# Fused two-layer decoder: the output transposes of the softmax attentions one slot earlier

## The edit

In both attentions, on TensorE and on VectorE alike, the transposes of the outputs of the batch before and the steps on them are done in slots 10 and 11 in place of 11 and 12. ScalarE's copy to `oT` stays in slot 9, the values products stay in slots 0, 4, 8 and 12, and the calls of `beside` stay where they were.

```diff
                         v.tensor_tensor(qk[:, g, 0, :], qk[:, g, 0, :].bitcast(f32), ps[:, 5, 0:T],
                                         ALU.subtract if causal else ALU.add).then_inc(s(L + "_mrg"), 1)
-                    if k in (11, 12) and p >= 0:
-
-                        t = k - 11
+                    if k in (10, 11) and p >= 0:
+
+                        t = k - 10
                         outputs(p, t)
...
                     if k % HPG == 0 and (group := lagging(k, b, 12)):
                         values(group[0], group[1] // HPG)
-                    if k in (11, 12) and b >= 1:
-                        token_rows(b - 1, k - 11)
+                    if k in (10, 11) and b >= 1:
+                        token_rows(b - 1, k - 10)
```

## What the kernel has to compute

```python
# layer 0, self-attention on layernorm(x), rotary q and k
attn = softmax(q @ k.T / sqrt(8))            # per batch and head, 256 x 256
x = x + (attn @ v).reshape(tokens, 128)
# layer 1, attention of layernorm(x) on ctx, causal, rows with mask != 0 masked whole
scores = where(mask + future != 0, -1e9, q @ k.T / sqrt(8))
x = x + (softmax(scores) @ v).reshape(tokens, 128) @ WO
```

## Where the time went without the edit

| | before |
|---|---|
| time, median of 3 runs | 466.13 us |
| profiled execution | 465.51 us, span 463.8 us |
| TensorE matmul busy | 425.1 us (92%) |
| VectorE busy | 344.5 us (74%) |
| ScalarE busy | 301.6 us (65%) |
| GpSimd busy | 144.8 us (31%) |
| mean granted TensorE clock | 0.974 |
| self-attention slots | about 32 to 104 us of the span |
| causal attention slots | about 196 to 273 us of the span |

### One profiled run, no edit

One profiled execution on the slowest core, in us unless ns is written; L12 is line 12 of the kernel. 1 busy time (PEld: TensorE's weight loads), 2 busy tenths in 40 slices (PEclk: granted clock), 3 DMA queues, 4 the chain that ended last, 5 costly groups with the idle time before them and its releaser, 6 DMA issues.

```text
span 463.8 us, 8248 instructions
## 1 busy us (share of the span) xinstructions
PE 425.1 (92%) x2634; PEld 334.4 (72%) x2634; DVE 344.5 (74%) x987; ACT 301.6 (65%) x592; POOL 144.8 (31%) x227
## 2 busy tenths in 40 slices
PE   7999899999996975898988978999999999999997
PEld 6677777768744964677866646888788888888885
DVE  6656867888679877678687777686868686868665
ACT  1777587643284623366654676878787878787882
POOL 5572300414183103365546311313121212121220
PEclk9999999999998987699999999999999999999999
DMA  7513552000220000011110020202020202020201
GB/s 264 136 42 110 157 154 68 19 1 2 80 102 1 1 1 0 23 33 33 31 28 21 0 93 0 93 0 91 2 91 1 92 0 92 0 91 2 91 7 40
DMA packets 15334, 24.30 MB, mean 52 GB/s; under 512 B 5184, under 2 KB 11968, under 8 KB 13888
## 3 DMA queue, kind: packets, MB, share of 16 engines
q1 hardware_dynamic: 14864, 22.97, 15.5%
q10 hardware_dynamic: 432, 0.85, 0.5%
HBM read 19.55 MB, written 0.59 MB: 43 GB/s over the span
## 4 chain that ended last, share of the span: by engine, by line
PE 45%; DVE 6%; issue 3%; ACT 2%; POOL 1%; POOLq 0%; DVEq 0%
PE ps L1832 6%; PE ps L1869 6%; PE ps L1868 6%; PE ps L1867 6%; PE ps L1834 6%; PE ps L1833 6%; DVE masked L964 2%; PE ps L1489 2%; PE ps L1446 2%; PE ps L1815 1%; PE ps L1456 1%; DVE odif L999 1%; ACT bigr L813 1%; PE ps L1501 1%; ACT ps L814 1%
## 5 line engine op out<-in xcount | busy, mean ns | idle before, releaser
L1244 DVE TENSOR_TENSOR bigr<-ps,bigr 128x512 fp32r<-128x512 f32 x128 | 86.1, 688 | 44.3 <-ACT ps L814 43.4
L813 ACT ACTIVATE bigr<-ps,b 128x512 fp32r<-128x512 f32 x128 | 90.0, 703 | 30.9 <-PE ps L1834 30.9
L672 ACT ACTIVATE big<-ps 128x512 f32<-128x512 f32 (+1 forms) x128 | 69.1, 549 | 46.8 <-PE ps L1456 45.1
L814 ACT ACTIVATE ps<-ps,b 128x512 f32<-128x512 f32 x128 | 86.9, 679 | 0.0
L546 POOL TENSOR_TENSOR xnT<-xnT,big 128x512 f32<-128x512 f32 x30 | 38.9, 1298 | 137.6 <-DVE big L1252 137.6
L1446 PE MATMUL ps<-bigr,qk 128*128 128x256 f32 (+1 forms) x256 | 63.0, 332 | 6.2 <-DVE nmax L971 2.6
L971 DVE TENSOR_REDUCE nmax<-ps 128x2 f32<-128x512 f32 x64 | 42.8, 689 | 19.2 <-PE ps L1446 18.7
L1446 PEld LDWEIGHTS ps<-bigr,qk 128*128 128x128 f32 x256 | 40.7, 197 | 20.5 <-issue 10.9
L1832 PE MATMUL ps<-k1hi,w1hi 128*128 128x512 f32 x128 | 52.1, 407 | 2.3 <-DVE bigr L1244 2.3
L964 DVE CUSTOM_DVE_ANT_0 masked<-ps,later 128x128 f32<-128x128 f32 (+1 forms) x128 | 39.2, 352 | 16.2 <-PE ps L1446 15.7
L1834 PE MATMUL ps<-k1lo,w1hi 128*128 128x512 f32 x128 | 50.7, 396 | 0.0
(11 more groups left out here) (222 smaller groups left out, 783.1 us busy)
## 6 DMA issues: line engine op xcount, KB each, us to landing
big<-gates SPq DMA_DIRECT2D x8, 1024.0 KB, 4.5
bigr<-qk SPq DMA_DIRECT2D x112, 32.0 KB, 1.9
wi<-in_wi SPq DMA_DIRECT2D x4, 512.0 KB, 4.3
wo<-in_wo SPq DMA_DIRECT2D x4, 512.0 KB, 4.6
big<-in_sel SPq DMA_DIRECT2D x1, 1024.0 KB, 6.3
wo<-in_w SPq DMA_DIRECT2D x1, 1024.0 KB, 4.9
wi<-in_w SPq DMA_DIRECT2D x1, 1024.0 KB, 7.0
x<-in_x SPq DMA_DIRECT2D x2, 256.0 KB, 3.2
```

The lines of the kernel that those rows point to most:

```text
L672: act.activation(prob[:, h % 8, c], ps[:, 2 + h % 2, c], ACT.Exp, scale=DH ** -0.5).then_inc(s(L + "_exp"), 1)
L813: act.activation(ghi[:, u % 2, c, :], ps[:, c, :], ACT.Gelu_apprx_tanh, bias=b1[:, u % E1, c:c + 1])
L814: act.activation(ps[:, c, :], ps[:, c, :], ACT.Gelu_apprx_tanh, bias=b1[:, u % E1, c:c + 1]).then_inc(s("ff1_gel"), 1)
L1244: v.tensor_tensor(glo[:, u % 2, c, :], ps[:, c, :], ghi[:, u % 2, c, :].bitcast(f32), ALU.subtract).then_inc(s("ff1_glo"), 1)
```

## Forecast, written ahead of the run

The prediction took TensorE, in turns with VectorE, to bound both attentions. Its losses, 1.8 + 1.4 + 0.9 + 0.4 = 4.5 us, were cut to 3.7 us for slack, giving 469.8 us, range 467.5 to 472.0.

## On the chip

Run time went up by 2.3%.

The changed kernel took 475.87 us (median of 4 runs, 472.07 to 478.06) against 465.97 us for the kernel before: ratio 1.0229, 95% interval 1.0177 to 1.0282. It is slower by 8.8 and 9.9 us, about two and a half times the 3.7 us of the forecast, and outside the stated range.

The account below looks back on a forecast made before the run.

Parts of the forecast that it names:

- The wait for the normalised outputs in the causal attention grows by the length of the values product: Causal attention, second transpose block: TensorE's 0.73 us wait for oN could grow by 0.86 us, oN coming at nearly the same time.
- Enough comes back later to leave 0.6 us per batch: Causal attention: later waits for VectorE shrink, leaving a loss of 0.6 us per batch, 1.8 us for three.
- The last causal pass costs 1.4 us: Fifth causal pass: the experts' first split follows VectorE's second output step, delaying up() and the oN transposes; 1.4 us.
- The self-attention loses 0.3 us a batch and 0.4 us at its end: Self-attention: first block waits for the copy to oT, the second waits again; 0.9 us for three batches, 0.4 at its end.
- A sum of 4.5 us may be cut to 3.7 for slack: Whole kernel: little of the 4.5 us loss is hidden, but slack may take up some, so 3.7 us was taken.
- The strongest other way: Slot 12 relieved, VectorE finishes outputs earlier, waits vanish: 0.5 us gained in each of six batches, 464.9 us; no separate chance.

## Review

### Why the prediction had the direction right and the size too small

The main cause: the second block of output transposes on TensorE has to wait until VectorE has finished with the first, and in the causal attention the change did not let it start any sooner (3.88 us behind slot 9's transposes of the maxima, 3.89 us before). It only took away the work that TensorE did in the meantime, the scores of slot 12 and the values product, 1.38 us in each batch. With the change in only the first three causal passes the kernel was 3.7 us slower. In the self-attention alone it cost 2.9 us, where the first block also has to wait for ScalarE's copy. In the last causal pass alone it cost 2.9 us; there VectorE's split for the experts slipped behind the second output step, and TensorE waited for it. Together that is 9.5 us, and the whole change cost 8.8 and 9.9 us in two measurements. With the second block put one slot later, behind the values product, only 2.3 us of it remained.

- **The wait for the normalised outputs in the causal attention grows by the length of the values product, 0.86 us, since VectorE's subtraction still ends with GpSimd's.** Right as far as it goes: 0.73 us became 1.57 us, and VectorE's subtraction still stretched to 0.86 us beside GpSimd's of 1.26 us. The Trainium skill, page "SBUF — State Buffer", section "SBUF: two separate sides", says that a VectorE instruction with two inputs in SBUF and a GpSimd one that reads SBUF exclude each other for a whole instruction; the trace agrees, as the stretched one ended 0.15 us behind GpSimd's, and those not beside it took 0.29 us.
- **Enough comes back later to leave 0.6 us per batch.** This step failed. Not only the values product but slot 12's scores too went behind the second block, so that a batch lost 1.37 to 1.39 us between slots 9 and 13, and later waits gave back only 0.6 us over all three batches: 3.5 to 3.7 us instead of 1.8.
- **The last causal pass costs 1.4 us, since the first split of the experts on VectorE slips behind the second output step.** The mechanism was right, and so was its size at full clock: 1.34 us in the one profile in which idle work stood in the waits and the clock stayed up. The term missed what followed, the clock: 2.4 to 3.0 us in the three profiles without that work.
- **The self-attention loses 0.3 us a batch and 0.4 us at its end.** The end was right, 0.43 us. The batches were mis-sized: against the profile of before each lost 0.93 us between slots 9 and 13 (the third one 0.4 us against two other profiles with this attention unchanged). With the first block in slot 10 and the second still in slot 12, a batch lost 0.46 to 0.48 us; that half is the first block, which waits for ScalarE's copy, and the other half is the second, which waits for VectorE. I had counted the second as "again" and then given a figure that did not even hold the first.
- **A sum of 4.5 us may be cut to 3.7 for slack.** Wrong way round. Beyond the 0.6 us above no stage showed slack, and an idle TensorE brought a cost that the sum did not have: the granted clock fell to 1.2 GHz from 235.9 to 239.3 us, behind the wait of 1.57 us, and from 276.9 to 280.3 us, behind waits of 1.39 and 1.99 us. With idle matmuls in these waits it stayed at 2.4 GHz in one profile. The Trainium skill, page "TensorE: Matmul & The Clock Gate", section "Part 1: The HAM clock gate", says that the clock follows how busy TensorE has been of late; the trace agrees in the last pass, where the clock fell in all three profiles with the long waits. How much this is worth in the median is not settled: with idle work the kernel took 471.39 us and without it 472.76 us, and the runs overlap.
- **The strongest other way, that VectorE finishes sooner and waits vanish, for 464.9 us.** VectorE did not finish sooner. The waits ahead of the transposes of oN did vanish, but that gave back only 0.1 to 0.4 us a batch.

Sizes that would have been right: 3.5 us for the first three causal passes, 1.3 for the last pass, 2.7 to 3.2 for the self-attention, about 1 to 2 for the clock: 8.5 to 10 us.

### What to carry to other kernels

Two steps that share one buffer through another engine want as much independent work between them as that engine's chain is long. Before moving one, ask whether the engine that is waited for will be done any sooner. If not, the price is all the work that changes from the near side of the wait to the far side, and not only its longest piece. Do the same for the engine that is waited for, whose own fillers may slip behind the chain. Where the trace shows no slack behind a wait, take the price at full size, and where a grown wait leaves TensorE idle, look in the profile for a fall of its clock behind it.

### What the runs showed of the hardware

The clock fell in some profiles and not in others behind the same wait. Three profiles with the new slots in the first three causal passes hold nine waits of 1.57 to 1.60 us at full clock; behind one of them the clock was at half for 3.4 us, behind the other eight nothing happened. In the last pass, with waits of 1.39 and 1.99 us close together, it fell in three of three profiles. The fall in the first three passes made its batch 1.43 us longer between slots 9 and 13 (7.61 against 6.18 us), of which 0.32 us came back before the next slot 1 (5.10 against 5.42 us).

The unchanged kernel varied too, from 461.83 to 467.74 us over 31 runs, with a mean granted clock between 0.963 and 0.978. Part of such a spread stands ahead of the change: in four of the eight profiles the clock fell near 10 us, and the first transposes of the maxima came at 24.9 to 26.6 us; in the other four it did not, and they came at 23.6 to 23.7 us. The changed kernel was profiled once each way.
